# Decoder block on one core: the values and probabilities of the causal attention as two float16 parts

## The chip, the cores and the metric

The kernel runs on one core of a Trainium2 chip. It uses TensorE (matmuls, into PSUM), VectorE, ScalarE, GpSimd and the DMA queues of SyncE, and orders their work itself, by semaphores. The metric is the device time of one execution in microseconds. A stretch of PSUM that one matmul can write, 512 float32 columns, is called a bank here.

## The reference, cut to what matters

One decoder layer on x (1 x 2048 x 256): a causal attention with one head of 256, a cross attention with 16 heads of 16 over 1601 context rows, and a quantised feed-forward block with a depthwise convolution. Only the first is touched by the change.

```python
Q = jnp.einsum('btd,ed->bte', x, Wq)
K = jnp.einsum('btd,ed->bte', x, Wk)
V = jnp.einsum('btd,ed->bte', x, Wv)
Qr = _rotate(Q, cos, sin)
Kr = _rotate(K, cos, sin)
scores = jnp.einsum('bqd,bkd->bqk', Qr, Kr) / jnp.sqrt(jnp.float32(d))
mask = jnp.tril(jnp.ones((T, T), dtype=bool), k=1)
scores = jnp.where(mask[None, :, :], scores, -jnp.inf)
attn = jax.nn.softmax(scores, axis=-1)
out = jnp.einsum('bqk,bkd->bqd', attn, V)
...
x = x + _L0_attn_ref(_layernorm(x, axis=-1), L0_attn_Wq, L0_attn_Wk, L0_attn_Wv)
x = x + _L0_xattn_ref(_layernorm(x, axis=-1), ctx_1024, ctx_1024, mask_BxS2_ik0, ...)
x = x + _L0_ffn_ref(_layernorm(x, axis=-1), ...)
```

A query row sees the keys up to one place ahead of it (`k=1`).

## The kernel before, in words

The program has three parts, one after the other: `attend` (the causal attention, to about 311 us of the trace), `cross_attention` and `feed_forward`. The change lies in `attend`.

The 2048 query rows are 16 tiles of 128. For tile `i`, `scores(i)` on TensorE puts the products with all visible keys into `s_ps`, four banks wide; queries and keys are already two float16 parts there, three products each. VectorE takes the largest of each row (`row_max`), ScalarE the exponential into `probs` (`exps`). The probabilities are then worked off in groups of up to four key tiles, 43 groups in all, numbered through (`GROUP`); `first_group(i)` is the number of tile `i`'s first. In group `g` TensorE turns the probabilities (`transposes(g)`, into one of two banks `tp`), ScalarE copies them to `probsT` (`copy_group`), and TensorE multiplies them with the values `v_sb` into `o_ps` (`values`), all in float32. `values` runs one group late and in two halves: in group `g` TensorE issues `transposes(g)`, the first two key tiles of group `g-1`, then what stands in `PLAN.mid[g]`, then the other key tiles of `g-1`, then `PLAN.end[g]`. At the first group of a tile it does `scores(i+1)` ahead of all that, and VectorE does `row_max(i+1)` and `residual(i-1)` (divide by the row's sum, add to `x_sb`, take its mean and variance), then `mid` and `end`.

`PLAN` is a table written out by hand. It spreads the rest of the work over the groups: layer norms, projections (`qk`, `v`, `kv`, `q`), the features of the cross attention's keys (`kf`), and from group 14 on 52 units `max`. A unit is one matmul of the cross attention's scores for the first round (L996) and a VectorE reduction of its bank (L845). Each task that needs a bank takes the next of a few that are free of scores: three of `s_ps` and `aux_ps` at first, `aux_ps` and one more up to group 19, and from group 20 to 38 `aux_ps` alone. A unit waits for the reader of the bank's last user. A group has a unit or two in `mid` and as many in `end`; a tile's first group has them in `end` only.

At the start the norms of the query and key weights (`ws`, `wt`, `wu`) give powers of two by which the rotated queries and keys are scaled ahead of their split in two parts.

## Time and profile before

| what | us |
|---|---|
| median of 3 runs (lowest, highest) | 928.86 (928.1, 930.16) |
| the profiled execution | 930.64 |
| its span in the trace | 928.8 |
| busy in the span: TensorE, VectorE, ScalarE, GpSimd | 827.7, 739.1, 650.8, 207.9 |

The span runs from the first to the last recorded instruction; 1.84 us of the profiled execution's time lie around it. Busy times add up what each engine worked; a stage is read from its own stretch of the trace, since the engine that sets the pace is not the same in all of them. In the rows, PE is TensorE, PEld its weight loads, DVE VectorE, ACT ScalarE, POOL GpSimd; an arrow `<-` at a row's end names what ended the engine's idle time.

### The profile page before, as it was taken

How to read it: one execution, taken by the hardware profiler on the slowest of the kernel's cores; microseconds unless marked ns; L12 is line 12 of the kernel's file. 1: busy time of each engine (PE TensorE's matmuls, PEld its weight loads, DVE VectorE, ACT ScalarE, POOL GpSimd, SP SyncE). 2: the span in 40 equal slices, each digit the busy share in tenths (PEclk: the TensorE clock that was granted, in tenths of full speed). 3: DMA queues.
4: the chain of work that ended last, by engine and by line, in shares of the span. 5: the costliest groups of instructions: out<-in, count | busy, mean ns of one | idle time of the engine just before them, and what ended most of it. 6: DMA issues, size and time to landing. Idle time of an engine off the chain costs nothing. (4 is left out here: it accounts for less than half of the span.)

```text
span 928.8 us, 18207 instructions
## 1 busy us (share of the span) xinstructions
PE 827.7 (89%) x7174; PEld 368.7 (40%) x7174; DVE 739.1 (80%) x1398; ACT 650.8 (70%) x1163; POOL 207.9 (22%) x278
## 2 busy tenths in 40 slices
PE   7889788899888889999999999999999998976675
PEld 5545566555555323222323232322232222334454
DVE  5456854655444889999999999999999997649976
ACT  1332542422322699999999999999999999854783
POOL 1260442300000001033133303330101000602652
PEclk9899999999999899999999999999999999989999
DMA  8000000000000200000000000000000000000002
GB/s 292 24 23 1 1 1 1 1 1 1 1 0 1 92 1 2 2 2 2 2 2 2 2 2 2 2 2 1 2 2 2 2 2 2 1 0 1 1 12 80
DMA packets 8995, 13.31 MB, mean 14 GB/s; under 512 B 1037, under 2 KB 7118, under 8 KB 8654
## 3 DMA queue, kind: packets, MB, share of 16 engines
q1 hardware_dynamic: 8910, 12.15, 3.9%
q8 instruction: 57, 0.93, 0.4%
q14 instruction: 28, 0.23, 0.1%
HBM read 9.92 MB, written 2.10 MB: 13 GB/s over the span
## 5 line engine op out<-in xcount | busy, mean ns | idle before, releaser
L1463 ACT ACTIVATE xprobs<-xs_ps 128x512 f32<-128x512 f32 x819 | 436.0, 597 | 26.6 <-PE xs_ps L1593 12.6
L1490 DVE TENSOR_REDUCE part_max<-m_ps 128x1 f32<-128x512 f32 x704 | 426.8, 680 | 12.8 <-PE m_ps L1569 10.9
L1604 PE MATMUL xo_ps<-xprobs,values_sb 128*32 128x256 f32 (+1 forms) x3328 | 268.3, 393 | 12.2 <-ACT outT L1439 6.9
L1593 PE MATMUL xs_ps<-q_feats,key_feats 52*128 52x512 f16 x819 | 245.7, 385 | 5.9 <-ACT xprobs L1463 4.4
L1569 PE MATMUL m_ps<-key_feats,q_feats 50*128 50x512 f16 x704 | 215.6, 384 | 0.0
L1604 PEld LDWEIGHTS xo_ps<-xprobs,values_sb 128*32 128x32 f32 (+1 forms) x3328 | 67.5, 108 | 149.8 <-ACT xprobs L1463 124.3
L1593 PEld LDWEIGHTS xs_ps<-q_feats,key_feats 52*128 52x128 f16 x819 | 54.2, 94 | 177.5 <-ACT xprobs L1463 142.6
L579 ACT ACTIVATE probsT<-tp 128x512 f32<-128x512 f32 (+3 forms) x43 | 23.2, 542 | 107.9 <-PE tp L1035 107.9
L1049 PE MATMUL o_ps<-v_sb,probsT 128*128 128x256 f32 x302 | 79.7, 391 | 3.4 <-DVE x_sb L865 2.3
L1049 PEld LDWEIGHTS o_ps<-v_sb,probsT 128*128 128x128 f32 x302 | 53.8, 193 | 15.8 <-issue 6.3
L1270 POOL TENSOR_TENSOR normal<-out_sb,xtotal_inv 128x256 f32<-128x256 f32 x16 | 9.9, 618 | 211.6 <-DVE xtotal_inv L1280 211.6
L1743 PE MATMUL h_ps<-xT,w1q 128*128 128x512 f16 (+2 forms) x192 | 36.4, 335 | 15.1 <-DVE conv L1887 12.2
L1569 PEld LDWEIGHTS m_ps<-key_feats,q_feats 50*128 50x128 f16 x704 | 46.4, 93 | 3.7 <-DVE part_max L1490 3.6
L845 DVE TENSOR_REDUCE part_max<-aux_ps 128x1 f32<-128x512 f32 x41 | 28.5, 695 | 20.9 <-PE aux_ps L996 20.4
L856 DVE TENSOR_REDUCE neg_row<-s_ps 128x1 f32<-128x129 f32 (+15 forms) x16 | 20.6, 1289 | 29.7 <-PE s_ps L1027 29.7
L1873 POOL TENSOR_TENSOR act_out<-act_out,quant_bc 128x768 f32<-128x768 f32 (+1 forms) x19 | 32.7, 1758 | 40.0 <-ACT quant_bc L1836 40.0
L1367 POOL TENSOR_SCALAR shift<-xneg_max 128x16 f32<-128x16 f32 x15 | 3.0, 203 | 171.0 <-DVE xneg_max L1499 171.0
L1023 PE MATMUL s_ps<-kT_high,qT_high 128*128 128x512 f16 (+4 forms) x86 | 28.9, 339 | 7.1 <-ACT probs L571 4.6
L1823 ACT ACTIVATE conv<-h_ps,cb_sb,cw_scaled 128x768 f32<-128x768 f32 (+1 forms) x24 | 22.0, 915 | 15.3 <-PE h_ps L1743 15.2
L1743 PEld LDWEIGHTS h_ps<-xT,w1q 128*128 128x128 bf16 x192 | 17.7, 104 | 33.9 <-issue 21.5
L1026 PE MATMUL s_ps<-kT_low,qT_high 128*128 128x512 f16 (+4 forms) x86 | 28.7, 339 | 0.0
L1027 PE MATMUL s_ps<-kT_high,qT_low 128*128 128x512 f16 (+4 forms) x86 | 28.4, 339 | 0.0
(287 smaller groups left out, 1095.9 us busy)
## 6 DMA issues: line engine op xcount, KB each, us to landing
out_dram<-x_sb SPq DMA_DIRECT2D x8, 256.0 KB, 2.2
x_sb<-x_dram SPq DMA_DIRECT2D x3, 512.0 KB, 10.3
cos_sb<-cos_dram SPq DMA_DIRECT2D x4, 256.0 KB, 4.8
sin_sb<-sin_dram SPq DMA_DIRECT2D x4, 256.0 KB, 5.3
ctx_sb<-ctx_in_dram SPq DMA_DIRECT2D x1, 1024.0 KB
q_feats<-max_rows SPq DMA_DIRECT2D x64, 2.0 KB
w1f<-w_dram SPq DMA_DIRECT2D x1, 1024.0 KB, 6.2
w2f<-w_dram SPq DMA_DIRECT2D x1, 1024.0 KB, 8.3
```

The source lines that it names most:

```text
L845: nc.vector.tensor_reduce(part_max[r][:, t, h, c:c + 1], aux("max", n), AX.X, ALU.max).then_inc(cross.max_read, 1)
L1023: nc.tensor.matmul(s_ps[:, cols], q_high[:, c, :], k_high[:, c, cols], start=c == 0, stop=False)
L1026: nc.tensor.matmul(s_ps[:, cols], q_high[:, c, :], k_low[:, c, cols], start=False, stop=False)
L1027: last = nc.tensor.matmul(s_ps[:, cols], q_low[:, c, :], k_high[:, c, cols], start=False, stop=c == CH - 1)
L1049: last = nc.tensor.matmul(o_ps[:, 0:D], probsT[0:k, g % 4, n * P:(n + 1) * P], v_sb[0:k, j, :], start=j == 0, stop=g == THROUGH[i] - 1 and ...
L1463: nc.scalar.activation(probs[n % 2][0:keys, h, :], score_bank(r, k, h)[0:keys, :], ACT.Exp, scale=1.0 / GAIN).then_inc(exps_done, 1)
L1490: nc.vector.tensor_reduce(parts[:, t, h, c:c + 1], bank[:], AX.X, ALU.max).then_inc(max_read, 1)
L1569: last = nc.tensor.matmul(bank[:], q_feats[r % GROUPS][half, h // 2, t * P:(t + 1) * P], key_feats[half, pair, c * BANK:(c + 1) * BANK], s ...
L1593: nc.tensor.matmul(score_bank(r, k, h)[0:keys, :], key_feats[half, (r % GROUPS * HG + h) // 2, k * P:k * P + keys], q_feats[r % GROUPS][ha ...
L1604: last = nc.tensor.matmul(o_ps[h * 32:(h + 1) * 32, cols], values_sb[0:keys, k, g * HG + h, :], probs[n % 2][0:keys, h, cols], start=k == ...
L1743: last = nc.tensor.matmul(h_ps[i % 2][:, lo:hi], w1q[:, c, f * P:(f + 1) * P], xT[part][:, c, a + lo:a + hi], start=c == 0 and part == 0, ...
L1873: nc.gpsimd.tensor_tensor(act_out[:, f, a:e], act_out[:, f, a:e], quant_bc[b % 2][:, 0:e - a], ALU.mult).then_inc(scaled, 1)
```

## The change

The values and the turned probabilities become two float16 parts each: a high part, which ScalarE's copy now writes, and a low part, the difference of the PSUM bank and the high part, which VectorE makes (`low_probs`, and for the values in the task `v`). A key tile's product is then three float16 matmuls (high with high, high with low, low with high) in place of one float32 matmul. The values' weights are scaled by a power of two (`part_unit[:, 2:3]`), which the row sums are multiplied by before the division; the exponential is lifted by a constant. `residual` no longer holds the mean and variance: they are a function of their own, `row_moments`, behind `low_probs`. In `values`, the first half now has both products of the high probabilities for all key tiles of the group, the second half the product of the low ones.

```diff
-        wa_square = over(area.at, "wa_square", [P, 2, CH, D])
-        v_sb = area.place("v_sb", [P, TILES, D])
+        wa_square = over(area.at, "wa_square", [P, 3, CH, D])
+        v_high, v_low = [area.place(f"v_{part}", [P, TILES, D], FP16) for part in ("high", "low")]
...
-        probsT = area.place("probsT", [P, 4, BANK])
+        pT_high, pT_low = [area.place(f"probsT_{part}", [P, 4, BANK], FP16) for part in ("high", "low")]
...
-            return {"turn": turn_copied, "wt": norms_read, "v": v_copied, "ctx": ctx_copied, "wq": wsum_read, "pk": peak_read, "kf": kf_copied,
+            return {"turn": turn_copied, "wt": norms_read, "v": v_parted, "ctx": ctx_copied, "wq": wsum_read, "pk": peak_read, "kf": kf_copied,
...
-                nc.scalar.activation(probsT[:, g % 4, 0:n], tp[g % 2][:, 0:n], ACT.Copy).then_inc(tp_copied, 1)
+                nc.scalar.activation(pT_high[:, g % 4, 0:n], tp[g % 2][:, 0:n], ACT.Copy).then_inc(tp_copied, 1)
...
-                v_steps.then(nc.vector.tensor_tensor(wa_square[:].rearrange("p j c d -> p c j d"), wa_sb[:, :, 0:2, :], wa_sb[:, :, 0:2, :], ALU.mult))
+                v_steps.then(nc.vector.tensor_tensor(wa_square[:].rearrange("p j c d -> p c j d"), wa_sb[:], wa_sb[:], ALU.mult))
...
+                nc.vector.tensor_scalar(wa_sb[:, :, 2, :], wa_sb[:, :, 2, :], part_unit[:, 2:3], None, ALU.mult).then_inc(v_weights, 1)
...
+                    elif kind == "v":
+                        dve.wait_ge(v_copied, n + 1)
+                        nc.vector.tensor_tensor(v_low[:, 2 * n:2 * n + 2, :], aux("v", n).rearrange("p (t d) -> p t d", t=2),
+                                                v_high[:, 2 * n:2 * n + 2, :], ALU.subtract).then_inc(v_parted, 1)
...
+            def low_probs(g):
+                n = len(GROUP[g][1]) * P
+                dve.wait_ge(tp_copied, g + 1)
+                if g >= 4:
+                    dve.wait_ge(pv_done, g - 3)
+                nc.vector.tensor_tensor(pT_low[:, g % 4, 0:n], tp[g % 2][:, 0:n], pT_high[:, g % 4, 0:n], ALU.subtract).then_inc(tp_parted, 1)
 
             def residual(i):
                 dve.wait_ge(probs_ready, i + 1)
+                v_steps.then(nc.vector.tensor_scalar(total[:, i:i + 1], total[:, i:i + 1], part_unit[:, 2:3], None, ALU.mult))
                 v_steps.then(nc.vector.reciprocal(total_inv[:, i:i + 1], total[:, i:i + 1]))
...
+
+            def row_moments(i):
                 dve.wait_ge(x1_done, i + 1)
...
                     if i:
                         residual(i - 1)
+                low_probs(g)
+                if i and g == first_group(i):
+                    row_moments(i - 1)
                 tasks(PLAN.mid[g])
                 tasks(PLAN.end[g])
...
             def transposes(g):
                 i, tiles = GROUP[g]
                 if g >= 2:
-                    pe.wait_ge(tp_copied, g - 1)
+                    pe.wait_ge(tp_parted, g - 1)
...
             def values(g, half):
                 i, tiles = GROUP[g]
-                mine = tiles[:2] if half == 0 else tiles[2:]
                 if half == 0:
                     pe.wait_ge(tp_copied, g + 1)
-                    pe.wait_ge(v_copied, tiles[-1] // 2 + 1)
+                    pe.wait_ge(v_parted, tiles[-1] // 2 + 1)
                     if tiles[0] == 0 and i:
                         pe.wait_ge(x1_done, i)
-                for j in mine:
+                else:
+                    pe.wait_ge(tp_parted, g + 1)
+                for j in tiles:
...
+                    if half == 0:
+                        nc.tensor.matmul(o_ps[:, 0:D], pT_high[0:k, g % 4, cols], v_high[0:k, j, :], start=j == 0, stop=False)
+                        nc.tensor.matmul(o_ps[:, 0:D], pT_high[0:k, g % 4, cols], v_low[0:k, j, :], start=False, stop=False)
+                    else:
+                        last = nc.tensor.matmul(o_ps[:, 0:D], pT_low[0:k, g % 4, cols], v_high[0:k, j, :],
+                                                start=False, stop=g == THROUGH[i] - 1 and j == tiles[-1])
+                if half:
+                    last.then_inc(pv_done, 1)
```

How the order moves is shown at tile 10 (groups 20 to 22), where `aux_ps` is the only bank for units. VectorE there before: the row maximum for tile 11, the residual of tile 9, then the units' reductions, one from the tile's first group, two from the second and one of two from the third.

```order
L856 TENSOR_REDUCE neg_row_132<-s_ps 128x1 [waits s_full]
L859 TENSOR_SCALAR bias_133<-neg_row_132,exp_scale_104 128x1 [waits dve_own]
L863 RECIPROCAL total_inv_135<-total_134 128x1 [waits probs_ready]
L865 SCALAR_TENSOR_TENSOR x_sb_49<-o2_ps,total_inv_135,x_sb_49 128x256 [waits pv_done,dve_own]
L868 BN_STATS stats_58<-x_sb_49 128x6 [waits x1_done]
L869 BN_AGGR meanvar_59<-stats_58 128x2 [waits dve_own]
L845 TENSOR_REDUCE part_max0_87<-aux_ps 128x1 [waits max_mm,dve_own]
L845 TENSOR_REDUCE part_max0_87<-aux_ps 128x1 [waits max_mm] x3
```

VectorE at the same place in the changed program (L853 is the unit's reduction, L874 the low part of a group's probabilities):

```order
L864 TENSOR_REDUCE neg_row_134<-s_ps 128x1 [waits s_full]
L867 TENSOR_SCALAR bias_135<-neg_row_134,exp_scale_105 128x1 [waits dve_own]
L878 TENSOR_SCALAR total_136<-total_136,part_unit_103 128x1 [waits probs_ready]
L879 RECIPROCAL total_inv_137<-total_136 128x1 [waits dve_own]
L881 SCALAR_TENSOR_TENSOR x_sb_49<-o2_ps,total_inv_137,x_sb_49 128x256 [waits pv_done,dve_own]
L874 TENSOR_TENSOR probsT_low_109<-tp2_0,probsT_high_108 128x512 [waits pv_done,tp2_copied]
L886 BN_STATS stats_58<-x_sb_49 128x6 [waits x1_done]
L887 BN_AGGR meanvar_59<-stats_58 128x2 [waits dve_own]
L853 TENSOR_REDUCE part_max0_87<-aux_ps 128x1 [waits max_mm,dve_own]
L874 TENSOR_TENSOR probsT_low_109<-tp2_1,probsT_high_108 128x512 [waits pv_done,tp2_copied]
L853 TENSOR_REDUCE part_max0_87<-aux_ps 128x1 [waits max_mm] x2
```

A low part now stands ahead of the first unit's reduction in each group, and in the tile's first group also one product with the row sums ahead of the residual.

TensorE at the second group of the same tile before: the four turns, the first two key tiles of the group ahead, the `mid` unit, the other two, the `end` unit.

```order
L1035 MATMUL tp2_1<-ident_50,probs2_0_105 128x128 [waits tp2_copied]
L1035 MATMUL tp2_1<-ident_50,probs2_0_105 128x128 x3
L1049 MATMUL o2_ps<-v_sb_100,probsT_107 128x256 [waits x1_done,v_copied,tp2_copied]
L1049 MATMUL o2_ps<-v_sb_100,probsT_107 128x256
L996 MATMUL aux_ps<-key_feats_79,q_wide_129 128x512 [waits max_read]
L1049 MATMUL o2_ps<-v_sb_100,probsT_107 128x256 x2
L996 MATMUL aux_ps<-key_feats_79,q_wide_129 128x512 [waits max_read]
```

The same place in the changed program (L1019 is the unit's matmul; between the fourth row and the fifth stand three more pairs of L1075 and L1076):

```order
L1058 MATMUL tp2_1<-ident_50,probs2_0_106 128x128 [waits tp2_parted]
L1058 MATMUL tp2_1<-ident_50,probs2_0_106 128x128 x3
L1075 MATMUL o2_ps<-v_high_100,probsT_high_108 128x256 [waits x1_done,v_parted,tp2_copied]
L1076 MATMUL o2_ps<-v_low_101,probsT_high_108 128x256
...
L1019 MATMUL aux_ps<-key_feats_79,q_wide_131 128x512 [waits max_read]
L1078 MATMUL o2_ps<-v_high_100,probsT_low_109 128x256 [waits tp2_parted]
L1078 MATMUL o2_ps<-v_high_100,probsT_low_109 128x256 x3
L1019 MATMUL aux_ps<-key_feats_79,q_wide_131 128x512 [waits max_read]
```

The `mid` unit now stands behind eight float16 products in place of two float32 ones, and between it and the `end` unit are four float16 products in place of two float32 ones; the order of the units, turns and waits on `max_read` is as it was.

## Rows read from the trace of the kernel before

**Rows 1.** The page, part 1: busy time of each engine in the span.

```profile
PE 827.7 (89%) x7174; PEld 368.7 (40%) x7174; DVE 739.1 (80%) x1398; ACT 650.8 (70%) x1163; POOL 207.9 (22%) x278
```

**Rows 2.** Three stretches: length, busy of each engine, granted clock, DMA.

```profile
100.00:120.00 20.00, 14.51 (x79) 10.94 (x78) 16.08 (x40) 11.73 (x27) 9.06 (x11) 0.92 0.00 0
200.00:220.00 20.00, 19.71 (x109) 12.97 (x108) 11.58 (x21) 6.92 (x10) 0.00 (x0) 1.00 0.00 0
240.00:260.00 20.00, 15.35 (x76) 9.42 (x75) 7.63 (x14) 5.71 (x7) 0.00 (x0) 1.00 0.00 1
```

**Rows 3.** The page, part 5: the products with the values, two passes each.

```profile
L1049 PE MATMUL o_ps<-v_sb,probsT 128*128 128x256 f32 x302 | 79.7, 391 | 3.4 <-DVE x_sb L865 2.3
```

**Rows 4.** Timeline (start, duration, engine): tile 10's third group, from unit to unit.

```profile
205.28 0.39 PE L996 MATMUL aux_ps<-key_feats,q_wide 128*128 128x512 f16 x1
...
205.51 0.60 PE L1035 MATMUL tp<-ident,probs 128*128 128x128 f32 x4
...
205.94 1.03 PE L1049 MATMUL o_ps<-v_sb,probsT 128*128 128x256 f32 x4
206.14 0.60 ACT L579 ACTIVATE probsT<-tp 128x512 f32<-128x512 f32 x1 [1.14 <-PE tp L1035]
...
206.81 0.38 PE L996 MATMUL aux_ps<-key_feats,q_wide 128*128 128x512 f16 x1
...
207.97 0.29 PE L999 MATMUL aux_ps<-key_feats,q_wide 128*128 128x65 f16 x4
```

**Rows 5.** Timeline: from tile 11's exponent bias and tile 9's residual to tile 10's first `mid` unit.

```profile
201.84 0.21 DVE L859 TENSOR_SCALAR bias<-neg_row,exp_scale 128x1 f32<-128x1 f32 x1
...
202.16 0.48 DVE L865 SCALAR_TENSOR_TENSOR x_sb<-o_ps,total_inv,x_sb 128x256 f32<-128x256 f32 x1
...
202.68 0.43 DVE L868 BATCH_NORM_STATS2 stats<-x_sb 128x6 f32<-128x256 f32 x1
...
203.35 0.69 DVE L845 TENSOR_REDUCE part_max<-aux_ps 128x1 f32<-128x512 f32 x1
...
204.10 0.39 PE L996 MATMUL aux_ps<-key_feats,q_wide 128*128 128x512 f16 x1 [0.21 <-DVE part_max L845]
```

**Rows 6.** Groups by line and timeline: nearest to the new operations.

```profile
L723 DVE TENSOR_TENSOR k_f<-s_ps,bx_sb 128x256 f32<-128x256 f32 (+1 forms) x10 | 4.2, 420 | 14.4 <-PE s_ps L945 14.4
...
45.72 0.27 PE L1026 MATMUL s_ps<-kT_low,qT_high 128*128 128x257 f16 x1
45.83 0.27 PE L1027 MATMUL s_ps<-kT_high,qT_low 128*128 128x257 f16 x1
```

**Rows 7.** Timeline: the weights' squares and sums, and TensorE's wait behind the rotations.

```profile
10.93 1.23 DVE L729 TENSOR_TENSOR wa_square<-wa_sb 128x1024 f32<-128x1024 f32 x1 [2.84 <-DMA wa_sb<-wa_dram]
...
12.19 1.22 DVE L730 TENSOR_REDUCE wa_norm<-wa_square 128x2 f32<-128x1024 f32 x1
...
28.89 3.75 PE L945 MATMUL s_ps<-wx_sb,ctxT 128*128 128x512 f32 x4 [3.26 <-DVE odd_cos L714]
```

**Rows 8.** Timeline: VectorE with and without GpSimd beside it; a wait in group 7.

```profile
59.63 0.48 DVE L865 SCALAR_TENSOR_TENSOR x_sb<-o_ps,total_inv,x_sb 128x256 f32<-128x256 f32 x1 [1.17 <-PE o_ps L1049]
59.71 1.26 POOL L617 TENSOR_TENSOR turned<-turned,odd_cos 128x512 f32<-128x512 f32 x1
...
74.80 1.38 DVE L696 TENSOR_SCALAR normed<-x_sb,meanvar,rstd 128x256 f32<-128x256 f32 x4
...
109.62 3.91 DVE L696 TENSOR_SCALAR normed<-x_sb,meanvar,rstd 128x256 f32<-128x256 f32 x4
...
116.91 1.09 PE L964 MATMUL aux_ps<-ident,normed 128*128 128x128 f32 x4 [2.42 <-DVE key_feats L822]
```

**Rows 9.** Timeline: tile 8's first group, two banks for units.

```profile
169.78 0.69 DVE L845 TENSOR_REDUCE part_max<-aux_ps 128x1 f32<-128x512 f32 x1
169.91 1.08 ACT L579 ACTIVATE probsT<-tp 128x512 f32<-128x512 f32 x2
```

**Rows 10.** Timeline: the last two groups' products, 16 passes in a row.

```profile
291.23 3.62 PE L1049 MATMUL o_ps<-v_sb,probsT 128*128 128x256 f32 x16
```

More of the change, by code:

```diff
@@ L6 @@
 from contextlib import ExitStack
+import math
 import numpy as np
@@ L199 @@
 PART_TOP = 32768.0
+LIFT = 10.0 * math.log(2.0)
 PART_LEAST = 1e-12
@@ L335, in attend @@
         k_parts = [area.place(f"kT_{part}", [P, CH, T], FP16) for part in ("high", "low")]
-        wa_square = over(area.at, "wa_square", [P, 2, CH, D])
-        v_sb = area.place("v_sb", [P, TILES, D])
-        wa_norm = area.place("wa_norm", [P, 2])
-        part_unit = area.place("part_unit", [P, 2])
-        part_back = area.place("part_back", [P, 2])
+        wa_square = over(area.at, "wa_square", [P, 3, CH, D])
+        v_high, v_low = [area.place(f"v_{part}", [P, TILES, D], FP16) for part in ("high", "low")]
+        wa_norm = area.place("wa_norm", [P, 3])
+        part_unit = area.place("part_unit", [P, 3])
+        part_back = area.place("part_back", [P, 3])
         exp_scale = area.place("exp_scale", [P, 1])
         probs = [area.place(f"probs2_{i}", [P, T]) for i in range(2)]
-        probsT = area.place("probsT", [P, 4, BANK])
+        pT_high, pT_low = [area.place(f"probsT_{part}", [P, 4, BANK], FP16) for part in ("high", "low")]
         normed_at = area.at
@@ L882, in _ @@
             residual(TILES - 1)
+            row_moments(TILES - 1)
             tasks(PLAN.end[NG])
@@ L904, in tasks @@
                         pe.wait_ge(sums_ready, 1)
-                        nc.tensor.matmul(bank("wt", 0)[:, 0:2], ones_f[:], wa_norm[:], start=True, stop=True).then_inc(norms_full, 1)
+                        nc.tensor.matmul(bank("wt", 0)[:, 0:3], ones_f[:], wa_norm[:], start=True, stop=True).then_inc(norms_full, 1)
                     elif kind == "wq":
@@ L1039, in values @@
                 i, tiles = GROUP[g]
-                mine = tiles[:2] if half == 0 else tiles[2:]
                 if half == 0:
                     pe.wait_ge(tp_copied, g + 1)
-                    pe.wait_ge(v_copied, tiles[-1] // 2 + 1)
+                    pe.wait_ge(v_parted, tiles[-1] // 2 + 1)
                     if tiles[0] == 0 and i:
                         pe.wait_ge(x1_done, i)
-                for j in mine:
+                else:
+                    pe.wait_ge(tp_parted, g + 1)
+                for j in tiles:
                     n = j - tiles[0]
                     k = min(P, width(i) - j * P)
-                    last = nc.tensor.matmul(o_ps[:, 0:D], probsT[0:k, g % 4, n * P:(n + 1) * P], v_sb[0:k, j, :],
-                                            start=j == 0, stop=g == THROUGH[i] - 1 and j == tiles[-1])
-                    if j == tiles[-1]:
-                        last.then_inc(pv_done, 1)
+                    cols = slice(n * P, (n + 1) * P)
+                    if half == 0:
[6 more added lines that the diff above has]
+                    last.then_inc(pv_done, 1)
             pe.wait_ge(consts, 9)
```

11 lines of the change are left out of this document (6 added, 5 removed).

## The prediction

> **What bounds the kernel now.** First I read the page's list of busy times: TensorE leads with 827.7 us of 928.8 [rows 1]. That is an average over three parts, so next come the stretches of equal length over the causal attention, which ends near 311 us. At 200 to 220 us TensorE is busy nearly all the time at a granted clock of 1.00, and VectorE little more than half of it: 19.71 and 11.58 of 20 us [rows 2]. At 100 to 120 us VectorE has more work than TensorE. So it looks as if every microsecond of matmul that is taken away in the later groups would come back as time. The groups by line say what there is to take: 302 passes, two for each of 151 key tiles [rows 3].
>
> Then the timeline of one group has to be read, since a busy engine need not be the one that sets the pace. In tile 10's third group [rows 4] the `end` unit of the group ahead starts at 205.28, the turns at 205.51, the first two key tiles at 205.94, the `mid` unit at 206.81 and the next `end` unit at 207.97: a group takes 2.69 us. The reader is to see the last step: `mid` to `end` takes 1.16 us, though the two key tiles between them need only 0.87 (205.94 to 206.81). Both units use `aux_ps`, so the second one waits for VectorE's reduction of the first. The pace of these groups is set by TensorE and that reduction together, with little to spare on either side. At a tile's first group the chain lies on VectorE altogether: residual, mean and variance, the reduction of the unit (0.69), and 0.06 us after its end the next `mid` unit, which had waited for it [rows 5].
>
> **The products.** Two key tiles take 0.87 us, so one takes 0.435 [rows 4]. Three float16 passes over 256 columns replace it. The nearest row is the scores' float16 matmul over 257 columns: starts 0.11 us apart, weight loads hidden [rows 6]. Three make 0.33, so a key tile saves 0.105 us, four save 0.42, all 151 save 15.9.
>
> The Trainium skill, page FP8 and Floating Point Precision, section TensorE Precision Notes, says that a true float32 matmul takes four passes through the array. By that rule three passes save a quarter of the products' time, which agrees with the row (0.435 is four times 0.11); by the rule alone the change would be worth about 16 us, the first rival below.
>
> But all that is saved lies in the second half of `values`: eight float16 passes (0.88) take the place of the first half's 0.87, and four (0.44) that of the second half's 0.87. Between `mid` and `end` TensorE waited for the reduction already, so there the shorter half saves nothing.
>
> **The low part of the probabilities.** VectorE now does one subtraction for each of 43 groups, 128x512 in most, PSUM less SBUF. No such row exists. A subtraction cannot take less than the like one of half the width, 0.42 [rows 6], nor more than two of those, 0.84. At that width a reduction of a PSUM bank takes 0.69 [rows 5]; I take 0.69. It is queued ahead of the group's units. In a group that follows another the chain is now: `end` unit to turns 0.23, turns to ScalarE's copy 0.63, the copy 0.60 [rows 4], a handover of about 0.05, the low part 0.69, the reduction of the `mid` unit 0.69, and 0.06 to the `end` unit [rows 5]. That is 2.95 against 2.69, so 0.26 more. TensorE, with 0.23 + 0.43 + 0.88 + 0.22 + 0.44 = 2.2 us of work, waits. Ten four-tile groups from 21 to 37 are of this kind; the one behind a first group has part of it hidden. I take 0.2 each: **+2.0**.
>
> At the five first groups of tiles 10 to 14 the chain residual, moments, reduction, unit gets the product with the row sums (between nothing and the 0.21 of the other one-column operation, say 0.15) and the low part (0.69): 0.8 each, but 0.6 at tile 11, whose residual waited for TensorE as well. **+3.8**. Queued behind are the units, and behind those every matmul of the next group.
>
> Tiles 8 and 9 have two banks and four units a group. At tile 8's first group ScalarE copies late: two copies from 169.91 to 170.99, after the features of the queries. The reductions that started at 169.78 [rows 9] must now wait for the first copy (170.45), the low part and the moments (202.68 to 203.35, 0.67 [rows 5]), until about 171.85, 2.1 us later. Followed to the next scores this leaves 1.85; the same walk gives 0.5 at tile 9. **+2.35**.
>
> **The start.** The weights' squares and their sums, 1.23 and 1.22 us [rows 7], get half as many columns more, 0.55 each, and the scaling of the values' weights is one more operation of 512 columns (four of 256 in 1.38 [rows 8], so between 0.35 and 0.7; 0.4). All stand on VectorE ahead of the first rotations, for which TensorE waited 3.26 us at 28.89 [rows 7]. **+1.5**. The constant lift and the wider columns of the norms cost nothing: same instructions.
>
> **Groups 0 to 13.** Where TensorE runs on, four tiles give 0.42; that counts in about four groups (-1.6). Where it waits for VectorE the low part costs: 0.3 in group 2, 0.1 in group 11, and most in groups 6 and 7. There TensorE waited 2.42 us at 116.91 for a bank that VectorE read late [rows 8], and ahead of that read VectorE gets a low part of two tiles (0.42), two of the values (0.69 each), 0.15 and a low part of 0.69: 2.6, of which I take 2.5. The values' other low parts lie in VectorE's idle time, ahead of nothing that TensorE waits for; without that cover they are 0.69 each. Together **+1.3**.
>
> One row warns here: four normalisations took 1.38 us alone and 3.91 at 109.62, beside GpSimd [rows 8]. If the low parts were stretched likewise, group 7 would cost some 4 us more. But the residual at 59.63, which reads PSUM and SBUF as the low part does, took 0.48 beside GpSimd's addition [rows 8], the same as at 202.16 without it [rows 5], so I add nothing. The Trainium skill, page SBUF — State Buffer, section Who interferes with whom, says that VectorE and GpSimd exclude each other when VectorE uses both SBUF ports or has two SBUF inputs; a low part has one, and by that rule too nothing is added.
>
> **The end.** Behind the last unit (group 38) no reduction stands between the products. TensorE runs through there: the last 16 passes take 3.62 us [rows 10]. Six groups' products shorter by 0.42 make 2.5, and 0.2 of waits go with them: **-2.7**. The last low part is ready before its half.
>
> **Sum.** 2.0 + 3.8 + 2.35 + 1.5 + 1.3 - 2.7 = +8.25. The profiled execution took 930.64, so it would be 938.9; that execution lies 1.8 over the median of the runs shown, 928.86, and from the median the forecast is **937.0**. With a low part of 0.42 the ten groups cost nothing, the first groups 2.6, tiles 8 and 9 1.4, the early groups 0.4, the start 1.2: +2.9, or 932. With 0.84 and the upper prices it is about +12, or 941.
>
> **Rivals.** *The products decide* (faster): TensorE's nine tenths of busy time say so, and by the quarter rule too. Then 15.9 less the start's 1.5 come back, 914.5. It holds in full only if the low part stays off the units' chain, which without it takes 2.26 us a group, TensorE's 2.2; break-even is a low part of 0.43. Against it speaks the order on VectorE.
>
> *The early groups keep their gain* (near no change): groups 0 to 13 hold 44 key tiles, 4.6 us. If VectorE's idle time hides all low parts there, +1.3 becomes -4.6 and the sum +2.4, 931. For it speaks VectorE's idle time before group 6, against it the wait at 116.91.
>
> *The clock falls* (slower still): with TensorE waiting 0.7 us in each group, the granted clock might drop as at 100 to 120 us, where it was 0.92 at 14.5 us of work in 20 [rows 2]. Over the 80 us from 200 that is some 6 us more, 943. Against it: at 240 to 260 us TensorE worked 15.35 us in 20, and the clock was 1.00 [rows 2].
>
> **Chances and range.** A difference under 0.2% (1.9 us) can hardly be told from none. Forecast 0.69; products decide 0.13; early groups 0.10; clock 0.08. This gives faster 0.14, same 0.07 (most of the second rival and the low edge of the forecast's bounds), slower 0.79. The range from 929 to 943 holds the forecast with the bounds of the low part, the second rival and half of the third, and leaves the faster case out.
>
> **What would show it.** In the changed trace: low parts of 0.6 to 0.75 us on VectorE, 43 of them; in plain groups of tiles 10 to 14 some 2.9 us from unit to unit, with units on TensorE waiting for the reduction and the reduction starting right behind a low part; the first `mid` unit of those tiles 0.8 us later behind the scores; three passes 0.11 apart; TensorE busy some 15 us less though the stage is longer; group 38 to the end shorter by 2.7; TensorE's wait behind the first rotations later by 1.5. I am wrong if the low part is well under 0.43, if units there don't wait, or if the granted clock of the later groups leaves 1.00.

## The result, and the profile after

| | us |
|---|---|
| before: median of 4 runs (lowest, highest) | 928.58 (928.10, 930.16) |
| after: median of 4 runs (lowest, highest) | 940.57 (939.49, 941.75) |
| ratio, 95% interval | 1.0126 (1.0109 to 1.0144) |
| the profiled execution after, its span | 940.22, 938.4 |

The change costs 12.0 us between the medians and 9.6 between the two spans; +8.25 was forecast. The busy times stand against [rows 1]: TensorE works 10 us less, VectorE 33 more. Part 1 of the page after, then the products and the low parts from its part 5:

```profile
PE 817.7 (87%) x7325; PEld 356.9 (38%) x7325; DVE 771.8 (82%) x1466; ACT 651.0 (69%) x1163; POOL 207.8 (22%) x278
```

```profile
L1075 PE MATMUL o_ps<-v_high,probsT_high 128*128 128x256 f16 x151 | 37.9, 283 | 5.4 <-DVE x_sb L881 5.1
...
L1076 PE MATMUL o_ps<-v_low,probsT_high 128*128 128x256 f16 x151 | 37.9, 282 | 0.0
L874 DVE TENSOR_TENSOR probsT_low<-tp,probsT_high 128x512 f16<-128x512 f32 (+3 forms) x43 | 26.7, 621 | 11.9 <-ACT probsT_high L582 11.5
```

The timeline after of tile 10's third group, which answers to [rows 4]. The reader is to see that ScalarE's copy, the low part (L874) and the `mid` unit's reduction (L853) stand one behind the other, and that the `end` unit (L1022) starts 0.74 us after that reduction's start, 0.06 after its end. From unit to unit it is 2.84 us, before 2.69:

```profile
211.66 0.39 PE L1019 MATMUL aux_ps<-key_feats,q_wide 128*128 128x512 f16 x1 [0.37 <-DVE part_max L853]
...
211.89 0.60 PE L1058 MATMUL tp<-ident,probs 128*128 128x128 f32 x4
...
212.52 0.60 ACT L582 ACTIVATE probsT_high<-tp 128x512 f16<-128x512 f32 x1 [2.08 <-PE tp L1058]
...
213.15 0.69 DVE L874 TENSOR_TENSOR probsT_low<-tp,probsT_high 128x512 f16<-128x512 f32 x1 [0.38 <-ACT probsT_high L582]
213.20 0.38 PE L1019 MATMUL aux_ps<-key_feats,q_wide 128*128 128x512 f16 x1
...
213.76 0.68 DVE L853 TENSOR_REDUCE part_max<-aux_ps 128x1 f32<-128x512 f32 x1
...
214.50 0.30 PE L1022 MATMUL aux_ps<-key_feats,q_wide 128*128 128x65 f16 x4 [0.49 <-DVE part_max L853]
```

Tile 10's first group, against [rows 5]. From the bias to the reduction it took 1.51 us (201.84 to 203.35), now 2.24; the product with the row sum and the low part are the two new links:

```profile
207.48 0.21 DVE L867 TENSOR_SCALAR bias<-neg_row,exp_scale 128x1 f32<-128x1 f32 x1
...
207.61 0.20 DVE L878 TENSOR_SCALAR total<-total,part_unit 128x1 f32<-128x1 f32 x1
207.85 0.16 DVE L879 RECIPROCAL total_inv<-total 128x1 f32<-128x1 f32 x1
208.05 0.48 DVE L881 SCALAR_TENSOR_TENSOR x_sb<-o_ps,total_inv,x_sb 128x256 f32<-128x256 f32 x1
...
208.45 0.68 DVE L874 TENSOR_TENSOR probsT_low<-tp,probsT_high 128x512 f16<-128x512 f32 x1
...
209.05 0.42 DVE L886 BATCH_NORM_STATS2 stats<-x_sb 128x6 f32<-128x256 f32 x1
...
209.72 0.69 DVE L853 TENSOR_REDUCE part_max<-aux_ps 128x1 f32<-128x512 f32 x1
...
210.46 0.39 PE L1019 MATMUL aux_ps<-key_feats,q_wide 128*128 128x512 f16 x1 [0.75 <-DVE part_max L853]
```

To see where time is lost, the start of the same instruction is compared in both traces, at the turns (L1035 before, L1058 after) that open a group:

| stretch | lag at its start and end, us | cost | forecast |
|---|---|---|---|
| start, to group 0 | 0, -0.07 | -0.1 | +1.5 |
| groups 0 to 13 | -0.07, +1.82 | +1.9 | +1.3 |
| tiles 8 and 9 (groups 14 to 19) | +1.82, +5.64 | +3.8 | +2.35 |
| tiles 10 to 14 (groups 20 to 37) | +5.64, +10.35 | +4.7 | +5.8 |
| group 38 to the first unit behind the last product | +10.35, +7.71 | -2.6 | -2.7 |
| to the first scores of the cross attention (311.62, now 318.55) | +7.71, +6.93 | -0.8 | 0 |
| cross attention, first round (to 348.78, now 359.40) | +6.93, +10.62 | +3.7 | 0 |
| the rest | +10.62, +9.6 | -1.0 | 0 |

The last three lines lie in code that the change doesn't touch. Both traces have there the same wait of TensorE for ScalarE, 3.36 us. The stretches from that wait on, of before and then of after (length; busy of PE, PEld, DVE, ACT, POOL; granted clock; DMA): after it the clock is at its lower level, 1.2 GHz (0.50), for about 3.4 us before (0.57 in one stretch), for about 10 us now. Of the 3.7 us of the first round 1.3 are lost ahead of that wait (the clock is 0.59 from 320 to 324 us after) and 2.4 behind it.

```profile
324.00:328.00 4.00, 0.74 (x10) 0.25 (x10) 1.67 (x4) 3.97 (x7) 0.00 (x0) 1.00 0.00 0
328.00:332.00 4.00, 3.94 (x29) 1.26 (x24) 2.98 (x5) 2.86 (x7) 0.00 (x0) 0.57 0.00 0
332.00:336.00 4.00, 3.91 (x46) 1.03 (x46) 2.89 (x6) 3.77 (x7) 0.00 (x0) 1.00 0.00 0
```

```profile
332.00:336.00 4.00, 0.64 (x4) 0.10 (x2) 1.43 (x3) 3.97 (x7) 0.00 (x0) 0.80 0.00 0
336.00:340.00 4.00, 4.00 (x26) 0.67 (x24) 2.26 (x4) 2.32 (x5) 0.00 (x0) 0.50 0.00 0
340.00:344.00 4.00, 3.85 (x30) 1.33 (x28) 2.12 (x4) 2.88 (x5) 0.00 (x0) 0.50 0.00 0
344.00:348.00 4.00, 4.00 (x50) 1.24 (x46) 3.33 (x7) 3.11 (x6) 0.00 (x0) 0.92 0.00 0
```

### The profile page after: what moved, and what is told of

Its sections match the earlier page's. It is cut to its first block and busy times, and to the rows that moved or that the text cites. A ratio compares the mean times of both kernels' runs of the same rounds, so it can differ in the third digit from the quotient of the medians.

```text
span 938.4 us, 18614 instructions
## 1 busy us (share of the span) xinstructions
PE 817.7 (87%) x7325; PEld 356.9 (38%) x7325; DVE 771.8 (82%) x1466; ACT 651.0 (69%) x1163; POOL 207.8 (22%) x278
## 5 line engine op out<-in xcount | busy, mean ns | idle before, releaser
L582 ACT ACTIVATE probsT_high<-tp 128x512 f16<-128x512 f32 (+3 forms) x43 | 23.2, 543 | 113.4 <-PE tp L1058 113.4
L1772 PE MATMUL h_ps<-xT,w1q 128*128 128x512 f16 (+2 forms) x192 | 34.0, 320 | 17.3 <-DVE conv L1916 14.4
L1075 PE MATMUL o_ps<-v_high,probsT_high 128*128 128x256 f16 x151 | 37.9, 283 | 5.4 <-DVE x_sb L881 5.1
L853 DVE TENSOR_REDUCE part_max<-aux_ps 128x1 f32<-128x512 f32 x41 | 28.2, 688 | 12.0 <-PE aux_ps L1019 11.4
L1076 PE MATMUL o_ps<-v_low,probsT_high 128*128 128x256 f16 x151 | 37.9, 282 | 0.0
L874 DVE TENSOR_TENSOR probsT_low<-tp,probsT_high 128x512 f16<-128x512 f32 (+3 forms) x43 | 26.7, 621 | 11.9 <-ACT probsT_high L582 11.5
```

The source lines that it names most:

```text
L1075: nc.tensor.matmul(o_ps[:, 0:D], pT_high[0:k, g % 4, cols], v_high[0:k, j, :], start=j == 0, stop=False)
L1076: nc.tensor.matmul(o_ps[:, 0:D], pT_high[0:k, g % 4, cols], v_low[0:k, j, :], start=False, stop=False)
L1772: last = nc.tensor.matmul(h_ps[i % 2][:, lo:hi], w1q[:, c, f * P:(f + 1) * P], xT[part][:, c, a + lo:a + hi], start=c == 0 and part == 0, ...
```

## The experiments

Theory A: what VectorE does ahead of the units, low part first of all, sets the groups' pace. Theory B: TensorE waits more, so its granted clock falls, and that is the loss. Each comparison has its own runs of the kernel before on the same chip; ratios are to these.

One trace is a poor measure for the lag of the changed kernel, because a fall of the clock in it counts too. Two kernels below, the one with two sums and the changed one with filled waits, have the changed kernel's code from group 14 to 38. Their lag grows there by 6.6 and 6.7 us, in both traces of the changed kernel by 8.5. Most of the difference, 1.3 us, arises at one place, tile 8's third group (group 16). So a gain in groups 14 to 38 is a gain only against 6.6.

**One link at a time.** The low part behind the `mid` tasks:

```diff
-                low_probs(g)
...
                 tasks(PLAN.mid[g])
+                low_probs(g)
                 tasks(PLAN.end[g])
```

> The low part of a group is queued on VectorE behind the reduction of the mid unit and ahead of that of the end unit; all else is as in the changed kernel (940.6 us). Theory A (the low part stands in the chain unit, reduction, unit): the mid unit's reduction comes 0.7 us earlier. In plain groups of tiles 10 to 14 the low part then lies where VectorE waited for the end unit, and a group takes some 2.7 us as before the change (-0.2 to -0.3 in ten groups), in the seven first groups of tiles 8 to 14 the mid unit's step comes 0.7 earlier: together -5 to -8 us, 933 to 936. Theory B (the time is lost in the granted clock, because TensorE waits): the units wait as long in all, the clock stays, and the time stays within 1.5 us of 940.6.

Measured: 940.75, ratio 1.0122 (1.0075 to 1.0168): nothing gained in all. In the plain group it did what A says (209.42 to 212.13 from unit to unit, 2.71 as before the change). At first groups it could do nothing: they have their unit in `end` only, so the low part still stood ahead of its reduction; that step of the expectation overlooked the plan. From group 14 to 20 the lag grew by 1.3 us, against 2.4 and 2.5 in the two kernels with the same code (3.8 in the changed kernel's trace); at the first groups of tiles 10 to 14 it grew by 0.1 or more over what it does there; between 240 and 260 us the clock was 0.89, and 2.3 us went there.

Mean and variance behind the units:

```diff
                 low_probs(g)
-                if i and g == first_group(i):
-                    row_moments(i - 1)
                 tasks(PLAN.mid[g])
                 tasks(PLAN.end[g])
+                if i and g == first_group(i):
+                    row_moments(i - 1)
```

> Only the mean and variance of a finished tile are queued behind both units of its first group instead of ahead of them. Theory A: the first mid unit of tiles 8 to 14 comes 0.67 us earlier, and with it the next group: -0.67 at each of seven tiles, and as much in some earlier tiles, -4 to -6 us, 935 to 937. Theory B: within 1.5 us of 940.6. This undoes nothing of the change; it tells whether the first groups' chain on VectorE is what ends last there.

Measured: 940.54, ratio 1.0116 (1.0075 to 1.0158), no median gain; but ten runs lie between 935.0 and 948.2, and with them the mean granted clock between 0.968 and 0.955. In the profiled run (935.02) groups 14 to 20 lost 2.5 and groups 20 to 38 4.2 us. That is 1.8 less together than after, but what the kernels with two sums and with filled waits lose there too (2.4 and 4.2, 2.5 and 4.2): the move alone gave nothing, and theory A's -4 to -6 failed. Its timeline at tile 10's first group shows why:

```profile
202.37 0.21 DVE L867 TENSOR_SCALAR bias<-neg_row,exp_scale 128x1 f32<-128x1 f32 x1
...
204.53 0.42 DVE L886 BATCH_NORM_STATS2 stats<-x_sb 128x6 f32<-128x256 f32 x1
204.68 0.39 PE L1019 MATMUL aux_ps<-key_feats,q_wide 128*128 128x512 f16 x1
...
205.20 0.69 DVE L874 TENSOR_TENSOR probsT_low<-tp,probsT_high 128x512 f16<-128x512 f32 x1
...
206.55 0.39 PE L1019 MATMUL aux_ps<-key_feats,q_wide 128*128 128x512 f16 x1 [1.05 <-DVE part_max L853]
```

The `mid` unit comes 2.31 us behind the bias instead of 2.98. But the mean and variance now stand ahead of the next low part and reduction, and the unit that waits for these comes 4.18 us behind the bias, as after (207.48 to 211.66): the work had only moved to the next link of the same chain. The spread of the ten runs made the clock of each run a question of its own (below).

The product with the row sum, and its reciprocal, ahead of the row maximum:

```diff
                 if g == first_group(i):
+                    if i:
+                        inverse(i - 1)
                     if i + 1 < TILES:
                         row_max(i + 1)
```

> The product of the row sum with the values' unit (the change added it) and the reciprocal are taken ahead of the next tile's row maximum, while VectorE waits for the scores, instead of between that maximum and the residual. Theory A: of 0.44 us (from the product's start to the residual's) all comes off the chain at the first groups of tiles 8 to 14, where products of the tile ahead are done by then, at the others part: -2 to -4 us, 936.5 to 938.5. Theory B: within 1.5 us of 940.6.

Measured: 935.85, ratio 1.0069 (1.0039 to 1.0100). From group 14 to 38 the lag grew by 4.5 us, 2.1 less than 6.6, some 0.4 at each first group from tile 10 to 14. For A, at the low end of its 2 to 4; the median fell by more. Its ten runs, too, spread from 933.6 to 945.2 (clock 0.973 to 0.955).

**The subtraction itself.** From group 14 on, one column of it:

```diff
-                n = len(GROUP[g][1]) * P
+                n = len(GROUP[g][1]) * P if g < 14 else 1
```

> From group 14 on (tiles 8 to 15) the low part is made of one column of each group only; the other columns keep what an earlier group left there, so the work of the subtraction is left out and its wait and its place in the order stay. The products all run. Theory A: the subtraction falls from 0.68 to about 0.15 us, 0.5 less in each of some 24 groups; in the ten plain groups of tiles 10 to 14 the chain goes from 2.95 to about 2.4, below the 2.69 of before, in the first groups 0.5 comes back each: -8 to -10 us, 931 to 933. Rival C (the shorter float16 passes with their weight loads cost more than the rows say, or the clock falls): the groups stay near 2.7 to 2.9, and the time at 937 to 940.

Measured: 937.74, ratio 1.0071 (1.0037 to 1.0105): 2.8 us under the changed kernel, not 8 to 10. From group 14 to 38 its lag grew by 3.6 us, 1.6 of them in one step at a clock of 0.91 (240 to 260 us), so the subtraction's work is worth 3.0 to 4.6 of the 6.6; each first group gets 0.49 back, a plain group only 0.13. The timeline of tile 10's third group there shows why. With a low part of 0.16 us, the group takes 207.57 to 210.28, 2.71 us, and no less: `mid` stands behind turns and eight passes (1.54 us behind the `end` unit), and the next unit still waits until 1.17 us after it for the reduction of its bank. So rival C had the time right, but not the reason: 1.54 is what the rows of the unit, the turns and the eight passes give (0.23 + 0.43 + 0.88):

```profile
207.57 0.39 PE L1019 MATMUL aux_ps<-key_feats,q_wide 128*128 128x512 f16 x1 [0.35 <-DVE part_max L853]
...
209.07 0.16 DVE L874 TENSOR_TENSOR probsT_low<-tp,probsT_high 128x1 f16<-128x1 f32 x1 [0.38 <-ACT probsT_high L582]
...
209.11 0.38 PE L1019 MATMUL aux_ps<-key_feats,q_wide 128*128 128x512 f16 x1
209.53 0.69 DVE L853 TENSOR_REDUCE part_max<-aux_ps 128x1 f32<-128x512 f32 x1 [0.30 <-PE aux_ps L1019]
...
210.28 0.29 PE L1022 MATMUL aux_ps<-key_feats,q_wide 128*128 128x65 f16 x4 [0.35 <-DVE part_max L853]
```

**More work for TensorE.** The product of the two low parts is added, four passes a group behind `mid`:

```diff
+                        nc.tensor.matmul(o_ps[:, 0:D], pT_low[0:k, g % 4, cols], v_low[0:k, j, :], start=False, stop=False)
                         last = nc.tensor.matmul(o_ps[:, 0:D], pT_low[0:k, g % 4, cols], v_high[0:k, j, :],
```

> The changed kernel with the fourth product (low times low) added: four passes more per group behind the mid unit, 151 passes of 0.11 us = 16.6 us more work on TensorE, VectorE's work and order unchanged. Theory A: from group 14 to 38 TensorE waited at the end unit already, so there it costs nothing; in groups 0 to 13, where TensorE runs on in part, up to +2, behind group 38 19 passes = +2.1: +2 to +4 us at equal clock. Theory B: the fuller TensorE keeps its clock, the mean goes from 0.967 to 0.971 or more, which gives back 0.7 us for each us of clock lost, some 3 us: the median stays within 1.5 us of the changed kernel.

Measured: 944.06, ratio 1.0166 (1.0145 to 1.0187), mean clock 0.970. From 940.57 that is +3.5, inside A's +2 to +4, outside B's 1.5: a third more passes, 16.6 us of them, cost 3.5. From group 14 to 38 the lag grew by 7.3 us, against 6.6 and 6.7 in the two kernels with the same code otherwise; 0.8 of it arise in one step (group 28 to 29) that takes 0.9 there and 1.7 here, the rest evens out, so in these groups the passes are as good as free. Groups 0 to 13 cost 1.9 more than in the changed kernel, the stretch behind group 38 some 1.8. The products don't set the pace of groups 14 to 38.

**The start.** Squares and sums for two weights; the values take the second one's unit:

```diff
-        wa_square = over(area.at, "wa_square", [P, 3, CH, D])
+        wa_square = over(area.at, "wa_square", [P, 2, CH, D])
...
-                nc.vector.tensor_scalar(wa_sb[:, :, 2, :], wa_sb[:, :, 2, :], part_unit[:, 2:3], None, ALU.mult).then_inc(v_weights, 1)
+                nc.vector.tensor_scalar(wa_sb[:, :, 2, :], wa_sb[:, :, 2, :], part_unit[:, 1:2], None, ALU.mult).then_inc(v_weights, 1)
```

> Only the start: the squares and sums of the weights' norms are made for two weights as before the change, and the values take the unit of the key weights (the work left out is the third norm and unit). The scaling of the values' weights stays. The squares and their sums fall by 0.55 us each, so TensorE's wait behind the first rotations ends 1.1 us earlier than in the changed kernel; at the start of group 0 the gain is between 0 (if the granted clock of 10 to 40 us falls elsewhere) and 1.1 us.

Measured: 940.07, ratio 1.0122 (1.0087 to 1.0157), from two runs. In its timeline TensorE's wait behind the first rotations ends at 28.82, before the change at 28.89 [rows 7], though the scaling of the values' weights (L744) is there. With three weights and the clock at 1.00 up to there, as in the run with four products, it ends at 29.74. Two timelines, first of this kernel:

```profile
11.73 1.22 DVE L733 TENSOR_REDUCE wa_norm<-wa_square 128x2 f32<-128x1024 f32 x1
...
17.56 0.47 DVE L744 TENSOR_SCALAR wa_sb<-wa_sb,part_unit 128x512 f32<-128x512 f32 x1
...
28.82 2.05 PE L968 MATMUL s_ps<-wx_sb,ctxT 128*128 128x512 f32 x2 [3.29 <-DVE odd_cos L717]
```

```profile
12.11 1.75 DVE L733 TENSOR_REDUCE wa_norm<-wa_square 128x3 f32<-128x1536 f32 x1
...
18.49 0.48 DVE L744 TENSOR_SCALAR wa_sb<-wa_sb,part_unit 128x512 f32<-128x512 f32 x1
...
29.74 1.94 PE L968 MATMUL s_ps<-wx_sb,ctxT 128*128 128x512 f32 x3 [3.29 <-DVE odd_cos L717]
```

So the scaling is hidden under the matmuls of the rotations, the wider sums cost 0.7 to 0.9 us there, and by group 0 nothing is left of it in any of these kernels that shows against the clock: the lag is -0.07 after and +0.03 here.

**All three moves, then the products split otherwise.** The second kernel also has four passes (high with high) ahead of `mid` and eight behind it:

```diff
                     if half == 0:
                         nc.tensor.matmul(o_ps[:, 0:D], pT_high[0:k, g % 4, cols], v_high[0:k, j, :], start=j == 0, stop=False)
-                        nc.tensor.matmul(o_ps[:, 0:D], pT_high[0:k, g % 4, cols], v_low[0:k, j, :], start=False, stop=False)
                     else:
+                        nc.tensor.matmul(o_ps[:, 0:D], pT_high[0:k, g % 4, cols], v_low[0:k, j, :], start=False, stop=False)
                         last = nc.tensor.matmul(o_ps[:, 0:D], pT_low[0:k, g % 4, cols], v_high[0:k, j, :],
```

> Row sum and reciprocal ahead of the row maximum, low part behind the mid unit, mean and variance behind both units, all in one kernel. At equal mean granted clock the three alone stood 2.5, 0.4 and 2.4 us under the changed kernel. Theory A (what VectorE does ahead of the units decides): they add up to about -5 us at equal clock, the groups 14 to 38 take within 1 us of what they took before the change, and what stays of the change is the early groups less the end: a span near the kernel before's at equal clock. Theory B (the granted clock is lower because TensorE does less and waits more; measured so far 0.972 in the kernel before, 0.967 in the changed one, and 0.7 us of span for each us of clock lost): the mean clock stays at 0.968 or below and the median stays 3 to 5 us above the kernel before.

Measured: 933.52, ratio 1.0028 (1.0003 to 1.0054). From group 14 to 38 the lag grows by 1.1 us instead of 6.6 to 8.5: A, nearly to its 1 us. The 2.4 us that the expectation gives the mean and variance alone are not in the lag of these groups. The mean clock over ten runs was 0.966 and the median 3.5 us over the runs of before beside it: B's numbers too.

> As the kernel with all three moves, and of the twelve passes of a group four (high times high) run ahead of the mid unit and eight behind it, instead of eight and four. In a plain group mid and end unit then stand nearly the same 1.1 us of TensorE work apart both ways, and each reduction of the unit ahead (0.22 + 0.2 + 0.69 + 0.06 = 1.17) has time: theory A says 2.4 to 2.6 us a group instead of 2.7, -0.1 to -0.3 in some seventeen groups: 2 to 4 us under the kernel with the three moves at equal clock. If the products' place does not matter, 0.

Measured: 929.57, ratio 1.0008 (0.9993 to 1.0023), 4 us under the kernel with the three moves. From group 14 to 38 the lag falls by 1.4 us where it grew by 1.1. The same group takes 2.37 us from unit to unit, 0.32 less than before the change; `mid` follows the `end` unit after 1.20 and the next follows `mid` after 1.17, and the low part lies behind the `mid` unit's reduction:

```profile
203.96 0.39 PE L1024 MATMUL aux_ps<-key_feats,q_wide 128*128 128x512 f16 x1
...
205.16 0.39 PE L1024 MATMUL aux_ps<-key_feats,q_wide 128*128 128x512 f16 x1
...
205.58 0.69 DVE L853 TENSOR_REDUCE part_max<-aux_ps 128x1 f32<-128x512 f32 x1 [0.49 <-PE aux_ps L1024]
...
206.19 0.68 DVE L874 TENSOR_TENSOR probsT_low<-tp,probsT_high 128x512 f16<-128x512 f32 x1
...
206.33 0.30 PE L1027 MATMUL aux_ps<-key_feats,q_wide 128*128 128x65 f16 x4
```

Its trace, of the fastest of ten runs, has the last group 5.35 us ahead of before, and the first scores of the cross attention 6.7 (304.92); the end of that stage's first round only 2.8 (345.98).

**The clock behind the last products.** Two turns of the identity behind each of the sixteen units there, once on the changed kernel, once on the last one (`fill` is 2 behind the last group and 0 elsewhere):

```diff
                         last.then_inc(cross.max_mm, 1)
+                        for _ in range(fill):
+                            nc.tensor.transpose(tp[0][:, 0:P], ident[:], ident[:])
```

> The changed kernel with two turns of the identity into a free bank behind each of the sixteen lead units after group 42, where TensorE waits for VectorE's reductions: 32 turns more, read by nobody, some 0.3 us of work in each wait. Theory B (TensorE's waits behind the last products bring the granted clock down, and the unforeseen 2.7 us of the cross attention's first 40 us are that): the clock of 290 to 350 us is 0.9 or more instead of 0.7 to 0.85, and 2 to 4 us come back. Rival: the fall there is not set by these waits: the clock stays, and the time is the changed kernel's within 1 us.

Measured: 941.08, ratio 1.0112 (1.0091 to 1.0134); the changed kernel beside it 941.64. The stretch from 300 to 320 us, of the changed kernel and then of this one:

```profile
300.00:320.00 20.00, 14.73 (x72) 8.23 (x69) 16.12 (x34) 5.78 (x10) 1.49 (x7) 0.83 0.03 5
```

```profile
300.00:320.00 20.00, 18.42 (x99) 10.27 (x96) 16.04 (x35) 5.11 (x9) 1.50 (x7) 1.00 0.04 7
```

TensorE's clock rose to 1.00 there, and no time came back there: the way from the last product to the cross attention took 16.6 us instead of 16.1, and VectorE was as busy as without them, 16 of 20 us. Behind the 3.36 us wait the clock fell all the same (0.78 from 320 to 340), though for less long: the lag grew by 1.0 us behind it instead of 2.4. That can't be put down to the filling, since traces of kernels without it have 2.4 (four), 0.75 to 1.1 (four) and none (two) at this wait, and the three filled ones 0.85 to 1.0. The time is the rival's, within 1 us of the changed kernel; its other half, that the clock stays, is not what happened.

> The three moves, the split of four and eight passes, and the same sixteen times two turns. Without the turns this stood at 929.6 us, 3 us under the kernel before at equal clock, though its groups reach the cross attention 5.3 us earlier: about 2.5 us were lost there in a lower clock. Theory B: these come back, 926 to 928, faster than the kernel before. Rival: 929 to 930.5, no difference to it.

Measured: 931.38, ratio 0.9991 (0.9974 to 1.0008), twelve runs from 926.5 to 932.9. The median lies above both stated ranges; as a ratio it is 0.0017 under that of the kernel without the turns, and the intervals overlap, so neither theory is shown here.

> As the one ahead, and the values' unit is put on at the eviction (ScalarE's copy takes it as its scale, VectorE's low part of the values multiplies by it) instead of scaling the weights at the start on VectorE. In the traces the scaling (0.48 us) lay under TensorE's matmuls for the first rotations, which started 0.85 us later for the wider sums alone: no difference, within 0.5 us of the kernel ahead. If the start's chain holds the scaling, 0.5 us less.

Measured: 931.85, ratio 1.0014 (0.9996 to 1.0031): no difference from the one ahead that can be told, as expected. No version was measured to be faster than the kernel before.

**The changed kernel again,** unaltered:

> The changed kernel unaltered, beside the others on one chip. Theory A+B: a part of the 12 us is instructions in VectorE's and TensorE's chains, a part is a lower mean granted clock (0.967 in four executions, against 0.972 to 0.974 in the kernel before); the medians should stand 9 to 12 us apart, and at equal mean clock 5 to 8. If the granted clock has nothing to do with it, executions of the two kernels at the same mean clock stand 10 or more apart.

Measured: 941.64, ratio 1.0115 (1.0092 to 1.0137). Each run has its mean granted clock. The 62 runs of the kernel before in the three comparisons go from 0.978 (eleven runs, 927.8 to 929.4) to 0.967 (three, 935.1 to 935.4); a line through them falls by 5.3 us for each 0.01, mean 930.7 at 0.973. The nine runs of the changed kernel have 0.960 to 0.969 and mean 941.6 at 0.965. At the same clock that line has 934.8 for the kernel before, though none of its runs lies below 0.967. At 0.967 and 0.969, where both kernels have runs, their means are 5.1 and 5.6 us apart. So some 5 to 7 us stay at equal clock, and the rest goes with the lower clock. That is a relation between runs, not a mechanism: the filled waits changed the mean clock without the time.

The two traces of the changed kernel, of 940.22 and 946.41 us, tell where such a difference can lie. At the turns of all 43 groups and at the end of the cross attention's first round they agree within 0.2 us. All 6.2 us between them arise behind 800 us, most of them in the feed-forward block, in code that the change doesn't touch. The clock there from 860 to 900 us is 1.00 in the first, 0.92 and 0.90 in the second:

```profile
880.00:900.00 20.00, 12.45 (x91) 8.02 (x92) 19.23 (x28) 17.62 (x26) 10.95 (x7) 1.00 0.00 1
```

```profile
880.00:900.00 20.00, 15.51 (x99) 10.04 (x98) 16.39 (x19) 16.43 (x23) 14.26 (x8) 0.90 0.00 0
```

## Why the prediction was right and where it failed

**Direction and mechanism held, but not every term.** Faster products gave no time back in groups 14 to 38, the low part entered the chain there, and the units wait for a reduction that starts right behind a low part. That the sum up to the last product is +8.25 in the forecast and +7.7 in the trace is in part luck: the start and tiles 10 to 14 fell short by 1.6 and 1.1, groups 0 to 13 and tiles 8 and 9 were over by 2.1 together. The rival in which the products decide fell with the fourth product; what the prediction said of it, that without the low part a group falls to 2.26 us and that 0.43 would be the break-even, is wrong. With eight passes ahead of `mid`, 2.7 us stay with no low part to speak of; it is the split of the passes that set them, and of the 0.15 us that a plain group lost the low part made 0.13. TensorE's busy time fell by 10 us, not 15: that of the products with the values fell by 13.6 (79.7 to 66.0), and the other matmuls, whose work is the same, took longer, as matmuls at the lower clock do (0.42 instead of 0.27 us for a pass at tile 8).

**The low part** was taken at 0.69 and takes 0.68 to 0.69 at full width. Beside GpSimd it isn't stretched either, as was assumed against the warning rows: two low parts of the values took 1.28 us while GpSimd made the keys' low parts. The longest of the eight in the run took 0.692. The rule of the Trainium skill, page SBUF — State Buffer, section Who interferes with whom, that a VectorE instruction with at most one SBUF input, outside the modes that use both ports, does not contend with GpSimd, agrees with this (1.28 us for the two). The timeline after of that place:

```profile
110.01 1.28 DVE L803 TENSOR_TENSOR v_low<-s_ps,v_high 128x512 f16<-128x512 f32 x2
110.27 2.28 POOL L630 TENSOR_TENSOR kT_low<-probs,kT_high 128x512 f16<-128x512 f32 x2 [3.92 <-ACT kT_high L517]
...
119.48 1.08 PE L987 MATMUL aux_ps<-ident,normed 128*128 128x128 f32 x4 [3.40 <-DVE key_feats L830]
```

**Groups 0 to 13**, +1.3 forecast, +1.9 measured. Between groups 0 and 1 the changed kernel gained 0.95, where the clock from 50 to 60 us was 1.00 and before 0.83. The wait that ended at 116.91 [rows 8] ends at 119.48, but after lost 2 us between groups 2 and 3 already, where its clock was 0.96. In the run with two sums, whose clock was 1.00 from 60 to 100 us as before, the lag is -0.36 at group 7, +1.64 at group 8 and +2.0 at group 11 (and +3.6 at group 14, with the clock at 0.91 from 120 to 160 us): the low parts ahead of that wait cost 2.0 where 2.5 was forecast, and of the saving of 1.6 in the early groups hardly any shows.

**Tiles 10 to 14**, +5.8 forecast, +4.7 measured: the plain group 2.84 instead of 2.95, the first group 0.73 instead of 0.8. Without the falls of the clock in the trace, in the kernels with two sums and with filled waits, it is +4.2.

**Tiles 8 and 9**, +2.35 forecast, +3.8 measured. The reduction that started at 169.78 [rows 9] starts at 174.04; less the lag of 2.23 that the units ahead of it have, that is 2.0 later, and 2.1 had been worked out. What follows was not foreseen: the clock is 0.67 in the four microseconds from 176, where it was 1.00 before. In the run with two sums it is low earlier (0.60 from 174 to 178), largely while TensorE waits for VectorE, and there the two tiles cost 2.4, with 1.9 and 0.4 where 1.85 and 0.5 had been worked out: most of the 1.5 over the forecast is the fall, at a place where TensorE sets the pace.

```profile
172.14 1.08 ACT L582 ACTIVATE probsT_high<-tp 128x512 f16<-128x512 f32 x2
172.76 0.69 DVE L874 TENSOR_TENSOR probsT_low<-tp,probsT_high 128x512 f16<-128x512 f32 x1 [1.64 <-ACT probsT_high L582]
...
174.04 0.69 DVE L853 TENSOR_REDUCE part_max<-aux_ps 128x1 f32<-128x512 f32 x1
```

**The end**, -2.7 forecast, -2.6 measured: the sixteen passes' successors run without a wait.

**The start** failed: +1.5 forecast, -0.1 measured. The sign given for it, TensorE's wait behind the first rotations, came later by more than forecast in the trace after, 31.71 against 28.89, behind a clock of 0.85 from 10 to 20 us; nothing of it was left at group 0:

```profile
31.71 0.67 PE L968 MATMUL s_ps<-wx_sb,ctxT 128*128 128x512 f32 x1 [3.03 <-DVE odd_cos L717]
```

The step that said all three operations stand ahead of the first rotations left out that VectorE waits for TensorE's matmuls there; the scaling fits into that wait, and 0.85 us of the sums is what TensorE sees at 29 us in the trace whose clock was 1.00 up to there. By group 0 the kernels stand level: the clock was low from 20 to 40 us before (0.83), and after from 0 to 20 (0.92), then 0.99.

**What the sum left out** is the clock. It was a rival with a chance of 0.08, priced at 6 us in the groups from 200 us on; it fell little there (0.97 from 220 to 240, 0.94 from 240 to 260), though that the clock of the later groups leaves 1.00 was one of the signs named for being wrong. It fell more at tile 8 and in the cross attention, and from that stage's first scores to the end the lag grew by 2.7. The last step, taking 1.8 off because the profiled run of before lay that far over its median, failed with it (the sum so taken is 937.1, not 937.0): of the kernel before 28 of 62 runs have a higher clock than the profiled one's 0.972, of the changed kernel none of nine. So +9.6 between the traces are +12.0 between the medians. What makes the clock fall for 3 us in one trace and for 10 in another behind the same wait stays open.

## What to carry to other kernels

Before shortening an engine's work, walk the chain between the two instructions that share a buffer: here it was unit, reduction, unit, and what counted was how the passes lay between the units and what VectorE had queued ahead of the reduction, not TensorE's nine tenths. Work for a later step, such as a low part needed one group on, belongs behind what another engine waits for now: three moves and another split took 11 us off the same arithmetic, while one of the moves alone, of the mean and variance, only shifted the work to the next link and gave nothing. Compare small differences run by run with the granted clock beside them, and stage by stage, since a kernel's own runs can differ by as much as a change is worth, and in code that it doesn't touch.

## What the runs showed of the hardware

The mean granted clock differs from run to run of one kernel on one chip: 0.967 to 0.978 for the kernel before, and the time by 7 us with it. Filling TensorE's waits raised the clock where it was filled (0.83 to 1.00) and gave no time there. A fall of the clock at tile 8 cost 1.3 us where TensorE set the pace, and nothing that shows where it largely waited for VectorE. A VectorE subtraction of 128x512 from PSUM and SBUF took 0.68 to 0.69 us, beside GpSimd too.
